# A decoder layer on one core: sixteen expert tiles with a table of their own, and the first values computed by halves of the heads

## The diff under test

There are two parts. First, sixteen of the 64 tiles get a table of their own. Blocks 0 and 1 have 4,096 rows, and at most 16 x 127 of them are in tiles that are not full, so 16 tiles are always full once these two blocks' rows are in place. Their table and its packing are placed behind the routing of block 1; their loads wait for the rows of blocks 0 and 1 alone, and not for the zeroed ends. The other 48 tiles use a second table, made when block 2 is counted. The times in the lists are set anew: 8 pairs begin at -3.4 on the scale of the end stage, 24 pairs at 5.6 (before: 32 pairs from 0).

Second, the values of block 0 are computed by halves of the heads, four banks at a time and pass by pass, each pass waiting only for the part it reads; four of the eight bank clearings and four small memsets move behind the first two splits on VectorE.

```diff
+FIRST_BLOCKS = GROUPS[0][:-1]
+LOADED = 16
+EARLY = (len(FIRST_BLOCKS) * TB * TOPK - NE * (P - 1)) // P // LOADED * LOADED
+TABLES = ((0, EARLY), (EARLY, TILES[0]))
...
-    for n in range(2 * NT):
+    for n in (*range(0, 2 * NT, 2), *range(1, 2 * NT, 2)):
         put(-9, "values", 0, n)
...
+        if b == FIRST_BLOCKS[-1]:
+            put(start + at["prefix"], "table", 0, 0)
+            put(start + at["prefix"] + 2, "pack", 0, 0)
         if b == GROUPS[GROUP_OF[b]][-1]:
             put(start + at["ends"], "ends", GROUP_OF[b], 0)
-            put(start + at["ends"], "table", GROUP_OF[b], 0)
+            put(start + at["ends"], "table", 0, 1)
...
+def tile_time(k):
+    early = EARLY // 2
+    return END["early"] + k * END["early_d"] if k < early else END["late"] + (k - early) * END["late_d"]
...
     for k in range(PAIRS_OF[0]):
-        put(k + MISC["rows_in"], "rows in", 0, k)
-        put(k, "tile turn", 0, k)
-        put(k + MISC["up"], "tile up", 0, k)
-        put(k + MISC["down"], "tile down", 0, k)
-    put(END["out"] + 1.5 * END["out_d"], "pack", 0, 0)
+        when, pace = tile_time(k), END["early_d"] if k < EARLY // 2 else END["late_d"]
+        put(when + MISC["rows_in"], "rows in", 0, k)
+        put(when, "tile turn", 0, k)
+        put(when + MISC["up"] * pace, "tile up", 0, k)
+        put(when + MISC["down"] * pace, "tile down", 0, k)
+    put(END["pack"], "pack", 0, 1)
...
                     if n == 0:
-                        for bb in GROUPS[b]:
+                        for bb in FIRST_BLOCKS:
                             sp.wait_ge(*scattered[bb](0, NT * TOPK))
+                    if 2 * n == EARLY:
+                        sp.wait_ge(*scattered[GROUPS[b][-1]](0, NT * TOPK))
                         sp.wait_ge(*ends_zeroed[b](0, NE))
                         sp.wait_ge(*spare_zeroed(0, sum(SPARE)))
...
+            def table(part):
...
+                if part == 0:
+                    link(dve.tensor_scalar(taken[:, 0:NE], upto[:, :], -1.0, float(EARLY), ALU.mult, ALU.add))
+                    link(dve.tensor_tensor(taken[:, 0:NE], taken[:, 0:NE], tiles_f[:, :], ALU.min))
+                    mark(dve.tensor_scalar(taken[:, 0:NE], taken[:, 0:NE], 0.0, None, ALU.max))
...
             split_x(0)
-            for n in range(QKV_PIECES):
+            for n in range(2):
                 split_low(n)
+            for bank in banks[FIRST_BANKS:]:
+                dve.memset(bank[:, :], 0.0).then_inc(banks_clear.sem, 1)
+            for n in range(2, QKV_PIECES):
+                split_low(n)
...
+            pe.wait_ge(*banks_clear(0, FIRST_BANKS))
+            pe.wait_ge(*x_high(0, 1))
+            for k in range(KD):
+                pe.wait_ge(*w_high(0, k + 1))
+                for i, j in ((0, 0), (1, 0), (0, 1)):
+                    if k == 0 and i:
+                        pe.wait_ge(*x_low(0, 1))
+                    if j:
+                        pe.wait_ge(*w_low(0, k + 1))
+                    for c in range(NT):
+                        ins = pe.matmul(bank_of("values", 0, 2 * c)[:, :], x_split[:, 0, i, k, P * c:P * c + P],
+                                        w_v[:, j, k, 0:512], start=k + i + j == 0, stop=k == KD - 1 and j == 1)
+                        if k == KD - 1 and j == 1:
+                            ins.then_inc(v_done.sem, 1)
```

More of the change, by code:

```diff
@@ L1 @@
+import itertools
 from contextlib import ExitStack
@@ L67 @@
 PAIR_BASE = [sum(PAIRS_OF[:g]) for g in range(NGRP)]
-LOADED = 16
 PER_E, PER_R = 4, 2
@@ L96 @@
              dispatch=23.98, keep=25.463, ends=27.507, dispatch_d=0.3)
[L98 to L103, removed]
-            k_features=0.49, output=0.486, project_out=0.237, turn_stream=0.182, queries=0.86, scores=0.5,
[L105 to L110, removed]
+CHAIN_2 = dict(first=3.234, first_d=0.034, out=4.173, out_d=0.158, norm1=4.657, turn=5.662, queries=6.036,
+               scores=6.832, scores_d=0.067, maxima=9.097, probs=9.702, probs_d=0.134, norm2=14.199, cross=14.914,
+               gate=16.543, route0=16.553, up=17.799, route1=17.339, route2=19.33, down=19.539, route3=19.34,
+               prefix=19.709, dispatch=20.949, keep=20.959, ends=20.969, dispatch_d=0.025)
+HOLD = dict(values=0.285, project=0.65, turn_keys=0.342, q_features=0.754, state=0.5, attend=0.427, turn_output=0.51,
+            k_features=0.49, output=0.486, project_out=0.237, turn_stream=0.182, queries=0.86, scores=0.5,
+            turn_maxima=0.309, probs=0.564, weigh=0.5, turn_cross=0.5, gate=0.494, shared_up=0.23, shared_down=0.612,
+            prefix=1.23, pack=0.49, weights=1.416, tile_turn=0.958, tile_up=0.454, tile_down=0.297, dense_gate=0.408,
+            dense_up=0.411, dense_weigh=0.86)
+MISC = dict(keys=4.126, tail=8.0, setup=-0.661, setup_d=1.0, load_x=2.087, split_x=-5.327, load_stream=12.607,
+            experts_0=-7.44, experts_1=0.934, rows_in=-2.436, up=1.92, down=3.6)
 def schedule():
@@ L181, in chain_jobs @@
     for n in range(NT * NG):
-        put(start + at["scores"] + n * at["scores_d"], "scores", b, n)
+        put(start + at["scores"] + (n // 4 * 4 + 3 if b == DENSE else n) * at["scores_d"], "scores", b, n)
     put(start + at["maxima"], "turn maxima", b, 0)
@@ L205, in chain_jobs @@
         put(start + at["keep"], "keep", b, 0)
+        if b == FIRST_BLOCKS[-1]:
+            put(start + at["prefix"], "table", 0, 0)
+            put(start + at["prefix"] + 2, "pack", 0, 0)
         if b == GROUPS[GROUP_OF[b]][-1]:
             put(start + at["ends"], "ends", GROUP_OF[b], 0)
-            put(start + at["ends"], "table", GROUP_OF[b], 0)
[L212 to L216, removed]
+            put(start + at["ends"], "table", 0, 1)
+END = dict(first=-4.321, first_d=0.2, out=-3.608, out_d=0.617, norm1=-0.273, turn=-0.263, queries=-0.064,
+           scores=-0.054, scores_d=0.211, maxima=7.925, probs=9.352, probs_d=0.226, norm2=17.932, cross=19.565,
+           gate=20.582, route0=20.715, up=21.293, route1=20.908, route2=21.704, down=22.55, route3=21.714,
+           weights=23.547, dense=23.612, dense_d=2.121, dense_2=1.322, pick=0.895, keep=2.005, sum=5.091, sums=37.0,
+           sums_d=1.0, sums_n=0.402, early=-3.421, early_d=1.1, late=5.6, late_d=1.05, pack=0.0)
+def tile_time(k):
+    early = EARLY // 2
+    return END["early"] + k * END["early_d"] if k < early else END["late"] + (k - early) * END["late_d"]
 def end_jobs(put_at, at):
@@ L238, in end_jobs @@
         put(when + END["sum"], "dense down", DENSE, e)
-        when += END["dense_d"] if when < PAIRS_OF[0] + MISC["down"] else END["dense_2"]
+        when += END["dense_d"] if when < tile_time(PAIRS_OF[0] - 1) + 1 + MISC["down"] else END["dense_2"]
     first = [(bb, c) for bb in GROUPS[0] for c in range(NT)]
@@ L418, in decoder_layer @@
         gap_of = sb("gap_of", [P, NE])
+        taken = sb("taken", [P, NE + 1])
         passed = sb("passed", [P, NE])
@@ L480, in decoder_layer @@
         KEY_BANK, VALUE_BANK = 6, 7
+        FIRST_BANKS = NT
         TOTAL_BANKS = (6, 7)
@@ L623, in value_turn @@
         def value_turn(b, n):
-            return n + 1 if b == 0 else NT * (n % 2) + n // 2 + 1
+            return NT * (n % 2) + n // 2 + 1
         def split_to(e):
@@ L810, in _ @@
                         sp.wait_ge(*t_kept(0, i - XG + 1))
-                    if n == 0:
-                        sp.wait_ge(*table_ready(0, b + 1))
+                    if 2 * n in (0, EARLY):
+                        sp.wait_ge(*table_ready(0, 1 if n == 0 else 2))
                     if 2 * n % LOADED == 0:
@@ L994, in setup @@
                                    scale=W_SCALE).then_inc(fs_high.sem, 1)
-            for n in range(3):
+            for n in range(4):
                 split_piece(n)
[L998 to L1001, removed]
+            for n, (half, c) in enumerate(itertools.product(range(2), range(NT))):
+                keep_values(0, 2 * c + half)
+                if n + 4 <= QKV_PIECES:
+                    split_piece(n + 4)
             for kind, b, n in SCHEDULE:
@@ L1121, in _ @@
                         t = (TILE_BASE[b] + 2 * n) // PER_E
-                        if n == 0:
-                            act.wait_ge(*table_ready(0, b + 1))
+                        if 2 * n in (0, EARLY):
+                            act.wait_ge(*table_ready(0, 1 if n == 0 else 2))
                         experts = loaded(mybir.EngineType.Activation, expert_i[0:1, t:t + LOADED // PER_E],
@@ L1158, in _ @@
             dve.memset(neg_half[:, :], -0.5).then_inc(v_ones.sem, 1)
-            for bank in banks:
+            for bank in banks[0:FIRST_BANKS]:
                 dve.memset(bank[:, :], 0.0).then_inc(banks_clear.sem, 1)
[L1161 to L1164, removed]
             def split_x(b):
@@ L1344, in slots @@
                 dve.tensor_copy(slot_i[:, b, :], slot_f[:, :]).then_inc(slots_ready.sem, 1)
-            def table(grp):
-                row = filled[:, grp, :]
+            def table(part):
```

(56 more changed lines are left out.)

## The computation

```python
# linear attention, seen as 4 x 512 tokens, chained over each sequence of 1024
q, k, v = heads(x @ Wq), heads(x @ Wk), heads(x @ Wv)          # 16 heads of 64
qp, kp = favor_plus(q, W_feat), favor_plus(k, W_feat)          # exp(x @ W - |x|^2 / 2), 128 features
y = causal_linear_attention(qp, kp, v) @ Wo
x = layernorm(x + y)
x = layernorm(x + cross_attention(ctx, x))                     # 32 half heads of 8
# experts: top 2 of 4 groups, then top 4 of the 8 experts in them
g = einsum('th,eih->eti', x, gate_proj)
u = einsum('th,eih->eti', x, up_proj)
expert_out = einsum('eti,ehi->eth', silu(g) * u, down_proj)
y = sum_k topk_weight[:, k] * expert_out[topk_idx[:, k]]
x = layernorm(x + y + shared_expert(x))
```

## The kernel as it stood

| | |
|---|---|
| time, median of 3 | 897.54 us |
| the profiled execution, its own time | 896.76 us |
| its span | 895.0 us |
| TensorE matmul busy | 766.8 us (86%) |
| VectorE busy | 614.9 us (69%) |
| ScalarE busy | 441.7 us (49%) |
| GpSimd busy | 330.0 us (37%) |
| mean granted TensorE clock | 0.945 |
| chain that ended last | TensorE 50%, VectorE 27%, ScalarE 7%, GpSimd 6% |

### Profiler output for the unedited kernel

The page is one execution under the profiler, slowest core; times in us unless marked ns, Lnnn a source line. Parts: engine busy times, 40 slices in busy tenths (PEclk is TensorE's granted clock), DMA queues, the critical chain, the costliest instruction groups (busy, mean ns, idle before and its releaser), DMA issues.

```text
span 895.0 us, 24047 instructions
## 1 busy us (share of the span) xinstructions
PE 766.8 (86%) x9348; PEld 514.7 (58%) x9348; DVE 614.9 (69%) x1580; ACT 441.7 (49%) x904; POOL 330.0 (37%) x368
## 2 busy tenths in 40 slices
PE   4889898989798997887889998998559998899973
PEld 1456555745466674545657655666436785677541
DVE  7677655468677777858788687468737657853667
ACT  4667566244774524375544444652014675465231
POOL 5212112011883111289711114530513454366663
PEclk9999999999999999999999999999868999999995
DMA  8265466030000001010110031152553343232552
GB/s 292 95 198 149 114 122 174 1 118 30 25 3 2 1 3 59 22 48 35 51 41 2 1 108 47 42 207 113 186 161 103 111 125 114 87 103 72 188 173 86
DMA packets 57701, 80.77 MB, mean 90 GB/s; under 512 B 15096, under 2 KB 45944, under 8 KB 57080
## 3 DMA queue, kind: packets, MB, share of 16 engines
q1 hardware_dynamic: 50936, 62.71, 23.3%
q0 software_dynamic: 5376, 15.47, 4.7%
q10 hardware_dynamic: 1280, 1.05, 0.5%
HBM read 42.65 MB, written 33.41 MB: 85 GB/s over the span
## 4 chain that ended last, share of the span: by engine, by line
PE 50%; DVE 27%; ACT 7%; POOL 6%; issue 5%; DMA 3%; SPq 2%; ACTq 1%; DVEq 0%
PE ps L1582 25%; PE ps L1588 9%; PE ps L1665 4%; DVE xmax L1441 3%; PE ps L1681 3%; PE ps L1646 2%; POOL rows_in L941 2%; DMA late_mem<-ffn_w 2%; DVE st L1254 2%; PE ps L1790 1%; ACT qk L1012 1%; PE ps L1859 1%; DVE rows L1271 1%; SPq L719 1%; DVE qk L1386 1%
## 5 line engine op out<-in xcount | busy, mean ns | idle before, releaser
L919 POOL TENSOR_TENSOR qk<-square,qk 128x512 f16<-128x512 f32 x64 | 77.6, 1212 | 369.5 <-ACT qk L1018 369.5
L1588 PE MATMUL ps<-attn_mem 128*64 128x65 f32 x1920 | 96.8, 226 | 2.9 <-DVE state L1405 2.2
L1582 PE MATMUL ps<-x_split,w_qkv 128*128 128x512 f16 x384 | 95.0, 384 | 0.2
L948 POOL DMA_INDIRECT rows_out<-attn_mem,dest x64 | 63.1, 985 | 85.8 <-ACT attn_mem L1132 74.4
L1588 PEld LDWEIGHTS ps<-attn_mem 128*64 128x64 f32 x1920 | 86.4, 142 | 4.1 <-issue 2.9
L1386 DVE SCALAR_TENSOR_TENSOR qk<-ps,qk 128x512 f16<-128x512 f32 x64 | 44.1, 689 | 52.0 <-ACT square L1015 51.7
L1012 ACT ACTIVATE qk<-ps 128x512 f16<-128x512 f32 x64 | 38.3, 598 | 75.3 <-PE ps L1582 75.3
L1582 PE MATMUL ps<-w_qkv,x_split 128*128 128x512 f16 x192 | 50.2, 408 | 24.6 <-DVE w_qkv L1179 12.1
L941 POOL DMA_INDIRECT rows_in<-rows,slot_i x48 | 47.6, 991 | 48.8 <-DVE slot_i L1344 37.2
L1026 ACT ACTIVATE attn_mem<-ps 128x512 f32<-128x512 f32 x64 | 34.7, 594 | 56.2 <-PE ps L1665 56.2
L1441 DVE TENSOR_REDUCE xmax<-ps 128x4 f32<-128x308 f32 x128 | 52.1, 470 | 12.4 <-PE ps L1766 12.3
(11 more groups left out here) (305 smaller groups left out, 2029.6 us busy)
## 6 DMA issues: line engine op xcount, KB each, us to landing
attn_mem<-rows_in SPq DMA_DIRECT2D x64, 144.0 KB, 2.3
late_mem<-ffn_w SPq DMA_DIRECT2D x17, 384.0 KB, 3.7
rows_in<-zero_row SPq DMA_DIRECT2D x32, 144.0 KB, 2.5
up_split<-late_mem SPq DMA_DIRECT2D x16, 256.0 KB, 2.5
x_stage<-xT SPq DMA_DIRECT2D x4, 512.0 KB, 5.9
down_split<-late_mem SPq DMA_DIRECT2D x16, 128.0 KB, 2.9
rows<-x SPq DMA_DIRECT2D x4, 512.0 KB, 4.9
xq<-late_mem SPq DMA_DIRECT2D x32, 64.0 KB, 2.1
```

The costliest lines, as they stand in the source:

```text
L919: pool.tensor_tensor(parts[:, 3, :], square[:, n % 2, :], parts[:, 2, :], ALU.subtract).then_inc(p_sql.sem, 1)
L948: pool.indirect_dma_start(rows_out[b], bass.IndirectOffsetOnAxis(ap=dest[:, i % YB, j:j + 1], axis=0), yb[:, i % YB, j, :], None).then_inc ...
L1582: ins = pe.matmul(dst, lhs(i), rhs(j), start=first and n == 0, stop=last and n == 2)
L1588: ins = pe.matmul(dst[at:at + COLS, :], lhs[:, at:at + COLS], rhs, start=start, stop=stop)
```

## A guess before measuring

TensorE was taken to bound most of the kernel, but not at the start or behind the last attention block, where the change acts. 2 + 6.5 + 3 + 3.5 - 1 = 14 us gave 883.5 us, range 873 to 891.

## Measured

Run time went down by 1.3%.

The kernel after takes 886.53 us (median of 4 runs, 883.16 to 887.99) for 897.79 us before (median of 4, 896.28 to 899.35): ratio 0.9867, 95% interval 0.9841 to 0.9894, about 11 us faster. The profiled execution took 887.98 us, its span is 886.2 us.

The account below looks back on a forecast made before the run.

Parts of the forecast that it names:

- The start: At the kernel's start, first matmul waits until 12.07 us; starting with what is there brings values forward about 3 us, 2 counted.
- The wait for the scattered rows: Behind the last attention block, TensorE's 6.53 us wait of the first tile rows for the third block's scatter goes.
- Three turns and one up product in the norm's wait: Before block 3's norm: some 6 us of matmuls move into the wait, some 3 us of splits delay VectorE; net 3 us.
- The clock: From 640 to 670 us, a fuller TensorE gets its full clock earlier: 15.4 us at about 0.6 become 9; 3.5 counted.
- The additional table: Small VectorE work amid attention, costing about 1 us.
- The rival: Around block 3's norm: tile splits and longer tables delay it, attention stalls, TensorE idles later; 902 us; slower by over 0.2%: 0.03.

## Review

### Why the prediction was right in its number, and not in its terms

883.5 us (873 to 891) was forecast and 886.53 us measured, faster by 11 us where 14 were forecast: direction and size held. Most terms of the sum did not, and that their errors cancel is luck. Below, "the norm" and "the maxima" are TensorE's turns of the last block's first norm and of its score maxima, and stages are lengths in single traces.

- **Main cause of the outcome.** The gain has two parts. The new start alone took 893.07 us (ratio 0.9937, for 0.9867 of the whole change). The rest lies behind the last attention block, where tiles now run while VectorE makes the norm and the maxima, in a new order of the work: from the norm to the maxima it takes 39.2 us for 48.1, while the road to the norm is 6.4 us longer. In the traces 3.7 us are won by the end of attention and 5.1 us behind it. Within the new kernel, putting the pairs of tiles back to their old places costs 8 us (894.64 us, ratio 0.9959), putting VectorE's maxima of the scores back into their old order costs 7 us (893.44 us, ratio 0.9945), and putting the 16 writes of zeroed ends back ahead of the third early pair's rows costs 5 us (891.43 us, ratio 0.992). The first two of these edits also change which PSUM banks some work uses, which was not timed apart. Added one after the other to the new start, with all other times old, the moves earn nothing in the time: the freed rows with a second table gave 0.9999, moving the pairs as well 1.006, setting the writes as well 1.0101.
- **The start, counted at 2 us of 3.** Too low. The new start alone gained 0.0063 (2.9 to 8.5 us by its interval), and the span in its trace is 3.7 us shorter; the loads behind it did not hold it. In the new order its share is not clear: the tiles without the new start took 887.84 us, ratio 0.9898, and this interval overlaps that of the whole change.
- **The wait for the scattered rows, counted at its full 6.53 us.** This term was too high, and how much too high depends on the order. On the old times, freeing the rows cut TensorE's idle time there from 6.54 to 1.57 us, and the stage from norm to maxima by 5.2 us. In the new order with the pairs at their old places, the same kernel with and without the wait differs by some 2 us (896.98 and 894.64 us; the intervals overlap): without it, a pair met the next wait, 2.62 us for the packed second table. A wait ended is worth its length only as far as nothing else stands right behind it.
- **Three turns and one up product in the norm's wait, net 3 us.** The price on VectorE was nearly right. The road to the norm became 6.4 us longer (19.9 to 26.3 us from the last turn of attention); with the pairs alone put back it is 22.6 us, so the tiles' work ahead of the norm costs 3.7 us, for some 3 us in the prediction, and the other new times 2.7 us. The place of the gain was wrong: TensorE's wait for the norm grew from 6.36 to 10.17 us, and what the moved work bought came behind the norm.
- **The clock, counted at 3.5 us.** TensorE's first products behind the norm still ran at the low of the two levels, 1.2 GHz (granted clock 0.53 from 640 to 650 us). From 650 to 670 us it was 0.67 and 0.62 in the kernel before and is 0.96 and 1.00 after, nearly or fully 2.4 GHz, and the queries took 2.75 us for 4.45 us. The Trainium skill, page "TensorE: Matmul & The Clock Gate", section "Part 1: The HAM clock gate", has these two levels, and has the array fall to the lower one when it is idle; that agrees with the 10.17 us of idling before the products at 0.53. The term was of the right kind; its own share was not timed apart.
- **The additional table, counted at 1 us.** Its steps take 3.7 us of VectorE in one piece. In the new kernel the part of the last block's attention that holds them takes 93.0 us, for 91.5 us with the new start alone, close to the 1 us counted. With the old times of the lists it was no small cost: 98.1 us, TensorE waited 1.86 and 1.17 us for VectorE, and the granted clock was 0.66 to 0.83 in the 30 us around it. In the trace this took back the 5.2 us that the freed rows earned between norm and maxima. What the new times do for this stretch was not priced.
- **What the sum had no term for.** The new times in the lists. One of them puts the four maxima of block 3's scores behind TensorE's group of four. Before, the first maximum of a group stood in VectorE's queue earlier than the matmul it needs, with work of the tiles behind it. With the old order put back it waited 3.60 us, and for the last 1.4 us of them the tile's work behind it was ready. VectorE's idle time before the maxima is 12.4 us before, 10.9 us with the old order put back and 2.7 us after. The Trainium skill, page "PSUM — Partial Sum Buffer", section "Engine vs sequencer instructions", says that VectorE's queue is a strict FIFO, first in and first out; the trace agrees, with tile work that starts only at 660.73 us behind that maximum.
- **The rival**, that tile splits delay the norm, attention stalls behind the first table and the time ends at 902 us, is near what the kernel with the pairs moved and the old times does: 903.96 us, with 9.6 us more on the road to the norm and 6.6 us more in the stretch of the first table. Its loss behind the norm did not come (46.6 us from norm to maxima, for 48.1). The new times are what keeps the two losses small.

Open is how the remaining new times share the rest. From the kernel with the moved pairs and the writes set (1.0101) to the kernel after (0.9867) is 21 us by the ratios, of which the maxima's order is worth 7 us in the kernel after. The traces put 16.2 us between these two, 9.8 us of it between norm and maxima and 9.9 us up to the second norm of the third block, amid the attention of the last; which of the held banks and chain times does that was not tried.

### What to carry to other kernels

In a kernel whose engines walk one list in order, price a move together with what it passes in every engine's queue: a freed or earlier piece of work earns little if the next wait stands right behind it, or if some engine has an early item there that blocks the rest. Look in the page for idle time in front of cheap instructions of an engine that others wait for (here 12.4 us before the score maxima), and put a consumer where its producer's group stands, not where its share of the group would be. When a change comes with refitted times, treat the times as part of it, and undo single places within the new kernel: what each move earned in time on top of the old times did not tell its worth among the new ones. Where other resources are dealt out from the same list (here the PSUM banks), an edit of one place changes them as well; hold them fixed if the order alone is to be priced.

### What the runs showed of the hardware that was not expected

- Issuing is slow enough to be a wait of its own: SyncE's 16 writes of zeroed ends (144 KB each) held its queue for 8.7 to 9.1 us, about 0.55 us each, and loads listed behind them start only then. TensorE idled 9.65 us for such a load.
- Two waits of TensorE, 3 us in all, went with a stretch of 30 us at granted clocks of 0.83, 0.83 and 0.66 where the kernel without them had 1.00, 0.88 and 0.95; the stage grew by 6.6 us. VectorE's 3.7 us of table steps stood ahead of the work that TensorE waited for.
- Runs of one and the same kernel on one chip spread over 1.2% (the kernel before, 28 runs, 891.39 to 902.43 us), where its first three runs had spread over 0.2%. The fastest of the 28 had a mean granted clock of 0.955, the slowest of 0.940.
